# f16 halves for the attention denominators, and a new order of x and residual loads, in the first stage of a two-layer convolution kernel

## The chip, the cores and the metric

The kernel runs on one core of one Trainium2 chip. The metric is device time in microseconds (us) of one execution. Times are given as the median of several runs; a separate profiled execution gives the trace.

The core has five engines with queues of their own: TensorE (PE in the rows; its weight loads are PEld), VectorE (DVE), ScalarE (ACT), GpSimd (POOL) and SyncE (SP), which here issues all DMA transfers. They wait for one another on semaphores only.

## The reference, cut to what matters

Eight images of 256 channels and 64x64 pixels go through two layers. Layer 0 adds a linear attention over all pixels to its input, and layer 1 adds a 3x3 convolution.

```python
# layer 0
q, k, v = jnp.split(ms, 3, axis=-1)            # ms: 1x1 projection of group-normalised x, and its 5x5 aggregate
q, k = relu(q), relu(k)
v   = pad(v, 1.0)                              # one more column of ones
kv  = einsum('bgnd,bgne->bgde', k, v)
out = einsum('bgnd,bgde->bgne', q, kv)
out = out[..., :-1] / (out[..., -1:] + EPS)    # the last column is the denominator
x   = x + conv1x1(out, w_proj)
...
# layer 1
x   = x + (quantised 3x3 conv of groupnorm(x) + bias)
```

## The kernel before, in words

`build` runs three phases one after the other. `phase_direct` does the 1x1 projection of all images, stores the projected grids to DRAM for the second phase, and carries the attention over the 32 direct heads to the end (`x1a`, the residual sum). `phase_conv` makes the aggregated heads, `phase_out` their attention and layer 1. The change lies in `phase_direct` (and in one constant that `phase_out` uses too).

**Tiling.** An image has 4096 pixels, cut into NCH = 8 chunks of 512. Channels stand on partitions, in two halves (ct or t = 0, 1). The projection has six output tiles T = 0 to 5 of 128 channels: k and v of the first half of the heads, k and v of the second, q of the first and q of the second. One projection (`project(b, T, n)`) is six matmuls of 512 columns, since both x and the weights are split into f16 high and low parts (`XH`, `XL`, `wqh`, `wql`) and three of the four products are kept (`matmul_pairs`, lines 115 to 120). It lands in one of three PSUM banks, and ScalarE (`write_grid`, even projections) or VectorE (odd ones) copies it into a grid in SBUF (`G`), which SyncE stores. The q tiles 4 and 5 are also kept, relu applied, as f32 in `RF`.

**One image's body.** First tiles 0 to 2, 24 projections numbered i = 0 to 23; behind projection i, for i below 20, stands step i of `attend` for the *previous* image. Then the transposes and the k-v sums of tiles 0 and 1 (`pair`), tiles 3 and 4, a second `pair`, and tile 5. During tile 5 the *next* image's x is split into its halves. Images 1 to 6 run in a hardware loop (`Fori`), images 0 and 7 outside it, and the last image's `attend` runs alone at the end.

**The steps of `attend`** (chunk n, s = i // 2):
- TensorE: for even i `denominators(s)`, then `spread(s-1)`; for odd i `output(s-2)`. `denominators` (line 847) puts 128 pixels of `RF` as f32 weights against `DF`, 16 columns, eight times. `output` is twelve matmuls of 512 columns.
- VectorE: `reciprocals` (lines 669 to 673), `scale_q` (line 679), `add_x` (line 687), which adds the output of chunk n to the residual chunk in `XR[n % 2]`. From i = 4 to 19 it also takes one statistics instruction a step on the next image's x (line 583), four for each x load.
- ScalarE: `repeat_reciprocals` (line 495) and the high half of the scaled q (line 502). GpSimd: its low half (line 415).
- SyncE, one queue, in order: for odd i `store_o(s-2)` (line 273), which waits for `add_x`, then `load_xr(s)` (line 267), which waits until the store out of the same buffer `XR[s % 2]` has landed. `load_x` of the next image (line 244, 1 MB each, four of them) stands at i = 0, 2, 4, 6, and the grid store of tile 0 at i = 7, tile 1 at i = 15, tile 2 at i = 23. The grid store of tile 5 is the last of the body, just ahead of the next body's i = 0.

**The split of x.** `XH[:, 0]` is ScalarE's (`x_high`, line 455), `XL[:, 0]` VectorE's (`x_low`, line 619); GpSimd makes both halves for the second channel half (`split_x`, lines 422 and 426), all eight chunks one after the other from tile 5 on.

Of the kernel before, what the change touches and what calls it, by code (L numbers as in the profile page):

```python
# [23 lines left out]
NPIX = S * S  # L24
HEADS = 32
D = 8
# [68 lines left out]
def normalised_attention_tiles(sb, images):  # L95

    return dict(
        dsum=[sb(f"dsum{i}", [128, 128], f32) for i in range(2)],
        rden=[sb(f"rden{i}", [128, 128], f32) for i in range(2)],
        rdx=[sb(f"rdx{i}", [128, 8 * 128], f32) for i in range(2)],  # L100
        qf=[sb(f"qf{i}", [128, 2, CHUNK], f32) for i in range(2)],
        qhl=[sb(f"qhl{i}", [128, 2, 2, CHUNK], f16) for i in range(2)],
        BD=sb("BD", [128, 128], f32), BDT=sb("BDT", [128, 128], f32),
        KS=[sb(f"KS{i}", [128, 2, 4], f32) for i in range(images)],
        DF=[sb(f"DF{i}", [128, 2, 16], f32) for i in range(images)],
        WE=[sb(f"WE{i}", [128, 2, 2, 256], f16) for i in range(images)])
# [16 lines left out]
def phase_direct(nc, K):  # L123
# [4 lines left out]
    with ExitStack() as st:  # L128
# [17 lines left out]
        XR = [sb(f"XR{i}", [128, 2, CHUNK], f32) for i in range(2)]  # L146
        zero = sb("zero", [128, 1], f32)
# [17 lines left out]
        LINKS = 16  # L165
# [4 lines left out]
        const_in, const_done = signal("const_in", 4, 16), signal("const_done", 1)  # L170
# [7 lines left out]
        xn_done = [signal(f"xn_done{i}", NCH) for i in range(2)]  # L178
# [10 lines left out]
        df_ready = signal("df_ready", 2)  # L189
# [47 lines left out]
        with nc.Block() as block:  # L237
            @block.sync
            def _(sp):
# [68 lines left out]
                def attend(b, i):  # L308
                    s = i // 2
                    if i % 2 and s >= 2:  # L310
                        store_o(b, s - 2)
                    if i % 2 and s < NCH:
                        load_xr(b, s)

                def body(sp, b, attends, more):
                    if not attends:
                        for n in range(NCH // 2):
                            if more:
                                load_x(b + 1, n)
                            if n % 2:  # L320
                                store_kernels(1 + n // 2)
                        for T in range(2):
                            store_grid(b, T, first=True)
                            store_kernels(3 + T)
                        store_kernels(5)
                        store_grid(b, 2)
                    for i in range(3 * NCH) if attends else ():
                        if i < ATTEND:
                            attend(b - 1, i)
                        if more and i % 2 == 0 and i < NCH:  # L330
                            load_x(b + 1, i // 2)
# [14 lines left out]
            def _(pool):  # L346
# [71 lines left out]
                def split_x(b, n, low=True):  # L418

                    pool.wait_ge(xf_done.sem, xf_done.at(b, 2 * n + 1))  # L420
                    pool.wait_ge(p_full.sem, p_full.at(b - 1, 5 * NCH + n))
                    pool.tensor_tensor(XH[:, 1, cols(n)], X[:, 1, cols(n)], view(zero, 0, (0, CHUNK)), ALU.add)\  # L422
                        .then_inc(xn_done[1].sem, 1)
                    if low:
                        pool.wait_ge(xn_done[1].sem, xn_done[1].at(b, n))
# [14 lines left out]
            def _(act):  # L440
# [129 lines left out]
            def _(dve):  # L570
# [21 lines left out]
                def group_deviation(b):  # L592

                    dve.wait_ge(mean_full.sem, mean_full.at(b, 0))
                    link(nc.vector.tensor_copy(small[:, 0, :], bank[GN_BANK][:, 0:2]))
# [5 lines left out]
                def group_variance(b):  # L601
                    dve.wait_ge(var_full.sem, var_full.at(b, 0))
                    nc.vector.tensor_scalar(small[:, 3, :], bank[GN_BANK][:, 0:2], EPS_GN, None, ALU.add)\
# [13 lines left out]
                def x_low(b, n, ct):  # L617
                    dve.wait_ge(xn_done[ct].sem, xn_done[ct].at(b, n))
# [29 lines left out]
                def averages(b, t):  # L648
# [9 lines left out]
                    nc.vector.tensor_scalar(DF[:, t, :], K.headsel[:], KS[:, t, 1:2], None, ALU.mult)\  # L658
                        .then_inc(df_ready.sem, 1)
# [6 lines left out]
                def reciprocals(b, n):  # L666
                    dve.wait_ge(den_full.sem, den_full.at(b, n))
                    dve.wait_ge(rd_done.sem, rd_done.at(b, n - 2))
                    nc.vector.tensor_scalar(A["dsum"][n % 2][:], ps(("den", n))[:, 0:128], EPS_ATT * S0 * S0 / NPIX, None,
# [3 lines left out]
                    nc.vector.reciprocal(A["rden"][n % 2][:], A["dsum"][n % 2][:]).then_inc(rd_done.sem, 1)  # L673
# [16 lines left out]
                def first(dve):  # L690
# [11 lines left out]
                    nc.vector.tensor_scalar(K.gavg[:], K.mask8[:], 1.0 / D, None, ALU.mult).then_inc(const_done.sem, 1)  # L702
# [67 lines left out]
            def _(pe):  # L770
                def group_mean(b, alone=False):
# [3 lines left out]
                    nc.tensor.matmul(bank[GN_BANK][:, 0:2], K.gavg[:], view(N["aggr"], 0, (2, 2)),  # L775
                                     start=True, stop=True).then_inc(mean_full.sem, 1)

                def group_var(b):
                    pe.wait_ge(v2_ready.sem, v2_ready.at(b, 0))
                    nc.tensor.matmul(bank[GN_BANK][:, 0:2], K.gavg[:], small[:, 4, :],  # L780
# [66 lines left out]
                def denominators(b, n):  # L847
                    if n == 0:
                        pe.wait_ge(df_ready.sem, df_ready.at(b, 1))
                        pe.wait_ge(q_relu.sem, q_relu.at(b, 15))  # L850

                    if n == 0:
# [43 lines left out]
                def first(pe):  # L896
                    pe.wait_ge(const_done.sem, const_done.at(0, 0))
# [395 lines left out]
def phase_out(nc, K):  # L1293
# [4 lines left out]
    with ExitStack() as st:  # L1298
# [86 lines left out]
        with nc.Block() as block:  # L1385
# [199 lines left out]
            def _(dve):  # L1585
# [45 lines left out]
                def group_deviation(b):  # L1631

                    dve.wait_ge(mean_full.sem, mean_full.at(b, 0))
                    link(nc.vector.tensor_copy(small[:, 0, :], bank[GN_BANK][:, 0:2]))
# [5 lines left out]
                def group_variance(b):  # L1640
                    dve.wait_ge(var_full.sem, var_full.at(b, 0))
                    nc.vector.tensor_scalar(small[:, 3, :], bank[GN_BANK][:, 0:2], EPS_GN, None, ALU.add)\
# [118 lines left out]
            def _(pe):  # L1761
# [10 lines left out]
                def group_mean(b):  # L1772
                    pe.wait_ge(stats_done.sem, stats_done.at(b, 0))
                    nc.tensor.matmul(bank[GN_BANK][:, 0:2], K.gavg[:], view(N["aggr"], 0, (2, 2)),
                                     start=True, stop=True).then_inc(mean_full.sem, 1)

                def group_var(b):
                    pe.wait_ge(v2_ready.sem, v2_ready.at(b, 0))
                    nc.tensor.matmul(bank[GN_BANK][:, 0:2], K.gavg[:], small[:, 4, :],
# [107 lines left out]
def build(nc, NB, xp, wqkvT, dwf, pwT, wpT, w1T, b1, ident, mask, hsel, zsel, out, scratch=None, upto=3):  # L1887
# [11 lines left out]
    with ExitStack() as st:  # L1899
# [6 lines left out]
        K.gavg = sb("gavg", [128, 128], f32)  # L1906
# [57 lines left out]
```

## Time and profile before

| | us |
|---|---|
| median of three runs | 3099.45 (3088.97 to 3099.51) |
| the profiled execution | 3100.67 |
| its span, first to last instruction | 3098.9 |
| PE busy | 2875.3 (93%) |
| DVE busy | 2239.4 (72%) |
| ACT busy | 1476.2 (48%) |
| POOL busy | 1413.1 (46%) |
| `phase_direct` | 0 to about 1215 |

The busy time of PE is a union of modelled spans, so a stretch with 93% need not be at its peak. An engine's busy share is an average over phases with different limits; what a change is worth is read from the stage in which it lies, and there from what was waited for last.

### The profile page before, as it was taken

To read this page: it belongs to the slowest core of one execution; us is meant where nothing else is said; L and a number is where in the kernel's file an instruction comes from. 1 tells how busy PE (TensorE), PEld (TensorE's weight loads), DVE (VectorE), ACT (ScalarE), POOL (GpSimd) and SP (SyncE) were. 2 spreads that over 40 slices of the span, in tenths; PEclk is the share of its full clock that TensorE was granted. 3 is DMA by queue.
4 is the path that set the end of the run, shared out by engine and by line. 5 is a ranking of instruction groups with operands and counts; after the bars stand their busy time and mean duration, and the time that the engine had idled before them with its cause. 6 is when DMAs were issued, how large, how long until landed. Compare 5 with 4: busy or idle time off the path is not lost. (4 is left out here: it accounts for less than half of the span.)

```text
span 3098.9 us, 70753 instructions
## 1 busy us (share of the span) xinstructions
PE 2875.3 (93%) x28192; PEld 1902.3 (61%) x28192; DVE 2239.4 (72%) x3341; ACT 1476.2 (48%) x2166; POOL 1413.1 (46%) x907
## 2 busy tenths in 40 slices
PE   5999999999999996999999999999969999999999
PEld 2666565656566664777777777777744544554554
DVE  5665665657566645888898989888578777877773
ACT  5636454555545443565656565655434323332230
POOL 8423131314040403876776777766355434344340
PEclk9999999999999997999999999999979999999999
DMA  7684756666666537777777777777343433343331
GB/s 227 223 259 138 213 163 185 182 193 190 183 184 176 164 131 201 166 171 164 171 170 165 171 164 170 165 166 169 92 154 103 137 117 123 119 141 130 116 116 68
DMA packets 287995, 499.00 MB, mean 161 GB/s; under 512 B 16945, under 2 KB 192177, under 8 KB 275377
## 3 DMA queue, kind: packets, MB, share of 16 engines
q1 hardware_dynamic: 287664, 494.31, 58.0%
q8 instruction: 243, 3.98, 0.6%
q14 instruction: 88, 0.71, 0.1%
HBM read 268.67 MB, written 225.57 MB: 159 GB/s over the span
## 5 line engine op out<-in xcount | busy, mean ns | idle before, releaser
L1864 PE MATMUL bank<-o_XQ,o_w 128*128 128x512 f16 x2304 | 517.4, 383 | 4.2 <-POOL o_XQ L1487 3.9
L1091 POOL TENSOR_TENSOR c_Xq<-c_Pq,c_Xq 128x1088 f16<-128x1088 f32 x128 | 352.6, 2776 | 154.2 <-ACT c_Xq L1112 154.2
L1091 POOL TENSOR_TENSOR c_Xv<-c_Pv,c_Xv 128x1088 f16<-128x1088 f32 x128 | 346.6, 2738 | 128.5 <-ACT c_Xv L1112 128.5
L1864 PEld LDWEIGHTS bank<-o_XQ,o_w 128*128 128x128 f16 x2304 | 225.1, 98 | 273.8 <-issue 9.8
L415 POOL TENSOR_TENSOR d_qhl<-d_qf,d_qhl 128x512 f16<-128x512 f32 x128 | 145.6, 1159 | 368.1 <-ACT d_qhl L502 368.1
L118 PE MATMUL bank<-d_XH,d_wqh 128*128 128x512 f16 x768 | 292.8, 381 | 20.2 <-issue 10.3
L118 PE MATMUL bank<-c_W5k,c_Xk 128*128 128x128 f16 (+1 forms) x2048 | 277.2, 207 | 26.6 <-DVE c_Xk L1165 20.1
L1165 DVE TENSOR_TENSOR c_Xk<-c_Pk,c_Xk 128x1088 f16<-128x1088 f32 x128 | 298.6, 2334 | 0.1
L119 PE MATMUL bank<-d_XH,d_wql 128*128 128x512 f16 x768 | 292.8, 381 | 0.0
L120 PE MATMUL bank<-d_XL,d_wqh 128*128 128x512 f16 x768 | 292.6, 381 | 0.0
L118 PE MATMUL bank<-c_W5v,c_Xv 128*128 128x128 f16 (+1 forms) x2048 | 277.8, 207 | 14.7 <-issue 14.7
L422 POOL TENSOR_TENSOR d_XH<-d_X,d_zero 128x512 f16<-128x512 f32 x64 | 79.2, 1237 | 455.4 <-PE bank L120 450.4
L119 PE MATMUL bank<-c_W5v,c_Xv 128*128 128x128 f16 (+1 forms) x2048 | 274.3, 207 | 3.5 <-issue 3.5
L120 PE MATMUL bank<-c_W5v,c_Xv 128*128 128x128 f16 (+1 forms) x2048 | 271.0, 207 | 5.5 <-issue 5.5
L119 PE MATMUL bank<-c_W5k,c_Xk 128*128 128x128 f16 (+1 forms) x2048 | 273.8, 207 | 2.0 <-issue 2.0
L120 PE MATMUL bank<-c_W5k,c_Xk 128*128 128x128 f16 (+1 forms) x2048 | 270.2, 207 | 2.3 <-issue 2.3
L632 DVE COPY d_G<-bank 128x512 f32<-128x512 f32 x192 | 131.3, 684 | 156.3 <-PE bank L120 80.3
L1468 POOL TENSOR_TENSOR o_qhl<-o_qf,o_qhl 128x512 f16<-128x512 f32 x128 | 147.0, 1170 | 201.8 <-ACT o_qhl L1551 201.8
L470 ACT ACTIVATE d_G<-bank 128x512 f32<-128x512 f32 x192 | 114.7, 598 | 227.6 <-PE bank L120 227.2
L118 PEld LDWEIGHTS bank<-c_W5k,c_Xk 128*128 128x128 f16 x2048 | 197.3, 98 | 38.9 <-issue 27.8
L1733 DVE TENSOR_SCALAR o_CQ<-bank 128x512 f16<-128x512 f32 x128 | 88.2, 689 | 178.2 <-PE bank L1864 178.0
L1544 ACT ACTIVATE o_rdx<-o_rden 128x1024 f32<-128x1024 f32 x64 | 67.6, 1057 | 296.0 <-DVE o_rden L1691 296.0
(183 smaller groups left out, 8320.8 us busy)
## 6 DMA issues: line engine op xcount, KB each, us to landing
grids<-d_G SPq DMA_DIRECT2D x64, 1156.0 KB, 10.1
grids<-d_G SPq DMA_DIRECT2D x16, 2312.0 KB, 11.2
c_Pk<-grids SPq DMA_DIRECT2D x32, 1156.0 KB, 8.9
c_Pv<-grids SPq DMA_DIRECT2D x32, 1156.0 KB, 8.6
c_Pq<-grids SPq DMA_DIRECT2D x32, 1156.0 KB, 10.5
d_X<-xp SPq DMA_DIRECT2D x32, 1024.0 KB, 13.0
d_XR<-xp SPq DMA_DIRECT2D x64, 512.0 KB, 4.3
x1a<-d_XR SPq DMA_DIRECT2D x64, 512.0 KB, 6.0
```

The source lines that it names most:

```text
L118: nc.tensor.matmul(out, wh, mh, start=start, stop=False)
L119: nc.tensor.matmul(out, wl, mh, start=False, stop=False)
L120: return nc.tensor.matmul(out, wh, ml, start=False, stop=stop)
L415: pool.tensor_tensor(A["qhl"][n % 2][:, t, 1, :], A["qf"][n % 2][:, t, :], A["qhl"][n % 2][:, t, 0, :], ALU.subtract).then_inc(ql_done.sem, 1)
L422: pool.tensor_tensor(XH[:, 1, cols(n)], X[:, 1, cols(n)], view(zero, 0, (0, CHUNK)), ALU.add)\
L470: act.activation(view(G[T % 3], grid_offset(n), (GRID, 2), (GW, 16), (1, 16)), view(ps(("p", i)), 0, (256, 2), (16, 16), (1, 16)), ACT.Copy)\
L632: nc.vector.tensor_copy(view(G[T % 3], grid_offset(n), (GRID, 2), (GW, 16), (1, 16)), view(ps(("p", i)), 0, (256, 2), (16, 16), (1, 16)))\
L1091: pool.tensor_tensor(rows_of_blocks(kind, odd, i, 1), grid_rows(kind, odd, i), rows_of_blocks(kind, odd, i, 0), ALU.subtract).then_inc(spl ...
L1165: nc.vector.tensor_tensor(rows_of_blocks("k", odd, i, 1), grid_rows("k", odd, i), rows_of_blocks("k", odd, i, 0), ALU.subtract).then_inc(s ...
L1468: pool.tensor_tensor(A["qhl"][n % 2][:, t, 1, :], A["qf"][n % 2][:, t, :], A["qhl"][n % 2][:, t, 0, :], ALU.subtract).then_inc(ql_done.sem, 1)
L1733: nc.vector.tensor_scalar(CQ[i % 2][:], ps(("c", i))[:], F16MAX, -F16MAX, ALU.min, ALU.max)\
L1864: ins = nc.tensor.matmul(ps(("c", i))[:], w1[:, tap * 2 + kt, mt * 128:(mt + 1) * 128], view(XQ[par], kt * PADW * PADW + (8 * n + tap // 3 ...
```

## The change

1. **Denominators.** `RF` chunk n is split into two f16 tiles: ScalarE copies it to `RH[n % 2]` (`direct_q_high`), GpSimd subtracts to `RL[n % 2]` (`direct_q_low`), and `denominators` multiplies the pairs with `matmul_pairs` against `DM`, the f16 halves of `DF`: 24 f16 matmuls in place of 8 f32 ones (16 in the records). Chunks 0 and 1 are split during tile 5, chunk n from 2 on inside `attend`, once the denominators of chunk n - 2 have been read.
2. **The split of x** is spread out. ScalarE and VectorE leave chunks 6 and 7 to the steps i = 1 to 4 of the next body, and ScalarE now makes both high halves of them. GpSimd splits chunks 0 to 3 in tile 5 (with RL of 0 and 1 between), 4 and 5 at i = 0 and 1, and only the low half of 6 and 7 at i = 3 and 5.
3. **Loads.** Residual chunks 0 and 1 are loaded ahead of the grid store of tile 5, those of x at i = 0, 4, 8, 12.
4. **Small.** The constant `gavg` goes; the division by 8 is in the operations that read the group sums. `dsum` is one tile in this phase, and `BD`, `BDT` share memory with `dsum[0]`, `rden[1]`.

```diff
@@ phase_direct, sync
-                    if i % 2 and s < NCH:
+                    if i % 2 and 2 <= s < NCH:
                         load_xr(b, s)
...
-                        if more and i % 2 == 0 and i < NCH:
-                            load_x(b + 1, i // 2)
+                        if more and i % 4 == 0 and i < 2 * NCH:
+                            load_x(b + 1, i // 4)
...
                     for T in range(3, 6):
+                        if T == 5:
+                            for n in range(2):
+                                load_xr(b, n)
                         store_grid(b, T)
@@ gpsimd
+                def direct_q_low(b, n):
+
+                    pool.wait_ge(den_full.sem, den_full.at(b, n - 2))
+                    for t in range(2):
+                        pool.wait_ge(rs_high.sem, rs_high.at(b, 2 * n + t))
+                        pool.tensor_tensor(RL[n % 2][:, t, :], RF[:, t, cols(n)], RH[n % 2][:, t, :], ALU.subtract)\
+                            .then_inc(rs_low.sem, 1)
+
                 def attend(b, i):
                     n = i // 2 - 1
+                    if i % 2 == 0 and 2 <= i // 2 + 1 < NCH:
+                        direct_q_low(b, i // 2 + 1)
...
                     if attends:
                         for i in range(ATTEND):
                             attend(b - 1, i)
-                    if more:
-                        for n in range(NCH):
-                            split_x(b + 1, n)
+                            for n in range(INSIDE, NCH):
+                                if i == (0, 1, 3, 5)[n - INSIDE]:
+                                    split_x(b, n, high=n < EARLY)
+                    for t in range(2):
+                        if more:
+                            for n in range(INSIDE // 2):
+                                split_x(b + 1, t * INSIDE // 2 + n)
+                        direct_q_low(b, t)
@@ scalar
+                def direct_q_high(b, n):
+
+                    act.wait_ge(den_full.sem, den_full.at(b, n - 2))
+                    act.wait_ge(q_relu.sem, q_relu.at(b, NCH + n))
+                    for t in range(2):
+                        act.activation(RH[n % 2][:, t, :], RF[:, t, cols(n)], ACT.Copy).then_inc(rs_high.sem, 1)
+
+                def x_high_late(b, n):
+
+                    x_high(b, n)
+                    act.wait_ge(xf_done.sem, xf_done.at(b, 2 * n + 1))
+                    act.activation(XH[:, 1, cols(n)], X[:, 1, cols(n)], ACT.Copy).then_inc(xn_late.sem, 1)
...
+                    if i % 2 and 2 <= s + 2 < NCH:
+                        direct_q_high(b, s + 2)
...
+                        if attends and i in (1, 3):
+                            x_high_late(b, EARLY + i // 2)
...
-                        if more:
+                        if more and n < EARLY:
                             x_high(b + 1, n)
+                        if n in (3, 5):
+                            direct_q_high(b, n // 2 - 1)
@@ vector
+                    link(nc.vector.tensor_copy(DM[:, t, 0, :], DF[:, t, :]))
+                    nc.vector.tensor_tensor(DM[:, t, 1, :], DF[:, t, :], DM[:, t, 0, :], ALU.subtract)\
+                        .then_inc(dm_ready.sem, 1)
...
+                        if attends and i in (2, 4):
+                            x_low(b, EARLY + i // 2 - 1, 0)
...
-                        if more:
+                        if more and n < EARLY:
                             x_low(b + 1, n, 0)
@@ tensor
                 def denominators(b, n):
...
+                    pe.wait_ge(rs_low.sem, rs_low.at(b, 2 * n + 1))
                     for p4 in range(4):
                         for t in range(2):
                             c = (p4 * 2 + t) * 16
-                            ins = nc.tensor.matmul(ps(("den", n))[:, c:c + 16],
-                                                   view(RF, t * NPIX + n * CHUNK + p4 * 128, (1, 128)), DF[:, t, :],
-                                                   start=True, stop=True)
+                            q = [v[:, t, p4 * 128:(p4 + 1) * 128] for v in (RH[n % 2], RL[n % 2])]
+                            ins = matmul_pairs(nc, ps(("den", n))[:, c:c + 16], q, (DM[:, t, 0, :], DM[:, t, 1, :]), True, True)
```

EARLY is 6 and INSIDE is 4.

## Rows read from the trace of the kernel before

**Rows 1.** Windows: stretch, then busy us of each engine, PEclk, DMA share, GB/s.

```profile
581.90:659.30 77.40, 74.71 (x434) 45.50 (x435) 49.37 (x81) 24.13 (x36) 27.87 (x25) 0.98 0.78 234
1019.70:1092.40 72.70, 72.70 (x434) 45.12 (x434) 41.75 (x64) 25.25 (x40) 29.20 (x26) 1.00 0.70 213
```

**Rows 2.** Timeline, PE: start us, us, engine line op, what it waited for.

```profile
638.32 0.58 PE L118 MATMUL bank<-d_qhl,d_WE 128*128 128x512 f16 x1 [2.62 <-DVE d_XR L687]
638.70 0.63 PE L119 MATMUL bank<-d_qhl,d_WE 128*128 128x512 f16 x1
...
659.34 0.93 PE L818 MATMUL bank<-id,d_G 128*128 128x128 f32 x7
```

**Rows 3.** Timeline, SyncE's DMA issues in the stage at 581.9.

```profile
602.62 0.40 SPq L273 DMA_DIRECT2D x1a<-d_XR  x1
609.13 0.38 SPq L267 DMA_DIRECT2D d_XR<-xp  x1
609.82 0.37 SPq L244 DMA_DIRECT2D d_X<-xp  x1
...
618.05 0.37 SPq L267 DMA_DIRECT2D d_XR<-xp  x1
...
632.92 0.38 SPq L267 DMA_DIRECT2D d_XR<-xp  x1
...
638.92 0.37 SPq L267 DMA_DIRECT2D d_XR<-xp  x1
...
644.61 0.37 SPq L267 DMA_DIRECT2D d_XR<-xp  x1
...
650.36 0.37 SPq L267 DMA_DIRECT2D d_XR<-xp  x1
```

**Rows 4.** Timeline, DVE, tile 5 and the stage behind it.

```profile
574.22 2.49 DVE L619 TENSOR_TENSOR d_XL<-d_X,d_XH 128x512 f16<-128x512 f32 x2
...
583.25 0.92 DVE L619 TENSOR_TENSOR d_XL<-d_X,d_XH 128x512 f16<-128x512 f32 x1
...
599.95 0.69 DVE L583 BATCH_NORM_STATS2 d_stat<-d_X 128x6 f32<-128x512 f32 x1 [2.88 <-DMA d_X<-xp]
...
654.23 1.29 DVE L687 SCALAR_TENSOR_TENSOR d_XR<-bank,d_XR 128x512 f32<-128x512 f32 x2 [2.24 <-DMA d_XR<-xp]
```

**Rows 5.** Timeline, PE, the first projection and the first denominators.

```profile
581.89 0.39 PE L118 MATMUL bank<-d_XH,d_wqh 128*128 128x512 f16 x1 [1.33 <-DVE d_XL L619]
...
583.19 1.85 PE L859 MATMUL bank<-d_DF,d_RF 128*128 128x16 f32 x16
584.89 0.38 PE L118 MATMUL bank<-d_XH,d_wqh 128*128 128x512 f16 x1
```

**Rows 6.** Timeline, PE in the last phase: f16 denominators, spread, what follows.

```profile
2551.66 0.17 PE L118 MATMUL bank<-o_DM,o_QP 128*128 128x16 f16 x1
...
2552.26 1.07 PE L1821 MATMUL bank<-id,o_rdx 128*128 128x128 f32 x8
2553.17 0.27 PE L1765 MATMUL bank<-id,o_BD 128*128 128x128 f32 x1
```

**Rows 7.** Timeline, POOL, first, third and last operation of the split.

```profile
570.87 1.04 POOL L422 TENSOR_TENSOR d_XH<-d_X,d_zero 128x512 f16<-128x512 f32 x1 [68.24 <-PE bank L120]
...
573.11 1.49 POOL L422 TENSOR_TENSOR d_XH<-d_X,d_zero 128x512 f16<-128x512 f32 x1
...
590.73 1.16 POOL L426 TENSOR_TENSOR d_XL<-d_X,d_XH 128x512 f16<-128x512 f32 x1
```

**Rows 8.** Timeline, SyncE in the stage at 1019.7: store 0 and load 2.

```profile
1037.91 0.39 SPq L273 DMA_DIRECT2D x1a<-d_XR  x1
1040.69 0.37 SPq L267 DMA_DIRECT2D d_XR<-xp  x1
```

**Rows 9.** Timeline, SyncE in the stage at 434.6: loads 2 and 3.

```profile
461.38 0.38 SPq L267 DMA_DIRECT2D d_XR<-xp  x1
...
471.89 0.37 SPq L267 DMA_DIRECT2D d_XR<-xp  x1
```

More of the change, by code:

```diff
@@ L95, in normalised_attention_tiles @@
 def normalised_attention_tiles(sb, images):
+    dsum = [sb(f"dsum{i}", [128, 128], f32) for i in range(images)]
+    rden = [sb(f"rden{i}", [128, 128], f32) for i in range(2)]
+    BD, BDT = (dsum[0], rden[1]) if images == 1 else (sb("BD", [128, 128], f32), sb("BDT", [128, 128], f32))
     return dict(
-        dsum=[sb(f"dsum{i}", [128, 128], f32) for i in range(2)],
-        rden=[sb(f"rden{i}", [128, 128], f32) for i in range(2)],
+        dsum=dsum, rden=rden, BD=BD, BDT=BDT,
         rdx=[sb(f"rdx{i}", [128, 8 * 128], f32) for i in range(2)],
@@ L146, in phase_direct @@
         XR = [sb(f"XR{i}", [128, 2, CHUNK], f32) for i in range(2)]
+        RH = [sb(f"RH{i}", [128, 2, CHUNK], f16) for i in range(2)]
+        RL = [sb(f"RL{i}", [128, 2, CHUNK], f16) for i in range(2)]
+        DM = sb("DM", [128, 2, 2, 16], f16)
         zero = sb("zero", [128, 1], f32)
@@ L164, in phase_direct @@
         GN_BANK = 3
-        LINKS = 16
+        LINKS = 20
+        EARLY, INSIDE = 6, 4
         wp = sb("wp", [128, 2, 256], f32)
@@ L177, in phase_direct @@
         xf_done = signal("xf_done", 16)
-        xn_done = [signal(f"xn_done{i}", NCH) for i in range(2)]
+        xn_done = [signal(f"xn_done{i}", n) for i, n in enumerate((NCH, EARLY))]
+        xn_late = signal("xn_late", NCH - EARLY)
         xl_done = [signal(f"xl_done{i}", NCH) for i in range(2)]
@@ L188, in phase_direct @@
         we_full, we_high, we_low = signal("we_full", 2), signal("we_high", 2), signal("we_low", 2)
-        df_ready = signal("df_ready", 2)
+        dm_ready = signal("dm_ready", 2)
+        rs_high, rs_low = signal("rs_high", 16), signal("rs_low", 16)
         den_full, den_read, rd_done, rx_done = (signal(n, NCH) for n in ("den_full", "den_read", "rd_done", "rx_done"))
@@ L416, in attend, with high_done, split_x @@
                                                A["qhl"][n % 2][:, t, 0, :], ALU.subtract).then_inc(ql_done.sem, 1)
[L418 to L423, printed above, removed]
+                def high_done(n):
+                    return (xn_done[1], n) if n < EARLY else (xn_late, n - EARLY)
+                def split_x(b, n, high=True, low=True):
+                    done, i = high_done(n)
+                    if high:
+                        pool.wait_ge(xf_done.sem, xf_done.at(b, 2 * n + 1))
+                        pool.wait_ge(p_full.sem, p_full.at(b - 1, 5 * NCH + n))
+                        pool.tensor_tensor(XH[:, 1, cols(n)], X[:, 1, cols(n)], view(zero, 0, (0, CHUNK)), ALU.add)\
+                            .then_inc(done.sem, 1)
                     if low:
-                        pool.wait_ge(xn_done[1].sem, xn_done[1].at(b, n))
+                        pool.wait_ge(done.sem, done.at(b, i))
                         pool.tensor_tensor(XL[:, 1, cols(n)], X[:, 1, cols(n)], XH[:, 1, cols(n)], ALU.subtract)\
@@ L594, in group_deviation @@
                     dve.wait_ge(mean_full.sem, mean_full.at(b, 0))
-                    link(nc.vector.tensor_copy(small[:, 0, :], bank[GN_BANK][:, 0:2]))
+                    link(nc.vector.tensor_scalar(small[:, 0, :], bank[GN_BANK][:, 0:2], 1.0 / D, None, ALU.mult))
                     link(nc.vector.tensor_tensor(small[:, 1, :], view(N["aggr"], 0, (2, 2)), small[:, 0, :], ALU.subtract))
@@ L602, in group_variance @@
                     dve.wait_ge(var_full.sem, var_full.at(b, 0))
-                    nc.vector.tensor_scalar(small[:, 3, :], bank[GN_BANK][:, 0:2], EPS_GN, None, ALU.add)\
+                    nc.vector.tensor_scalar(small[:, 3, :], bank[GN_BANK][:, 0:2], 1.0 / D, EPS_GN, ALU.mult, ALU.add)\
                         .then_inc(var_ready.sem, 1)
@@ L617, in x_low @@
                 def x_low(b, n, ct):
-                    dve.wait_ge(xn_done[ct].sem, xn_done[ct].at(b, n))
+                    if ct and n >= EARLY:
+                        dve.wait_ge(xn_late.sem, xn_late.at(b, n - EARLY))
+                    else:
+                        dve.wait_ge(xn_done[ct].sem, xn_done[ct].at(b, n))
                     nc.vector.tensor_tensor(XL[:, ct, cols(n)], X[:, ct, cols(n)], XH[:, ct, cols(n)], ALU.subtract)\
@@ L774, in group_mean @@
                         pe.wait_ge(o_done.sem, o_done.at(b - 1, -2))
-                    nc.tensor.matmul(bank[GN_BANK][:, 0:2], K.gavg[:], view(N["aggr"], 0, (2, 2)),
+                    nc.tensor.matmul(bank[GN_BANK][:, 0:2], K.mask8[:], view(N["aggr"], 0, (2, 2)),
                                      start=True, stop=True).then_inc(mean_full.sem, 1)
@@ L779, in group_var @@
                     pe.wait_ge(v2_ready.sem, v2_ready.at(b, 0))
-                    nc.tensor.matmul(bank[GN_BANK][:, 0:2], K.gavg[:], small[:, 4, :],
+                    nc.tensor.matmul(bank[GN_BANK][:, 0:2], K.mask8[:], small[:, 4, :],
                                      start=True, stop=True).then_inc(var_full.sem, 1)
@@ L896, in first @@
                 def first(pe):
-                    pe.wait_ge(const_done.sem, const_done.at(0, 0))
+                    pe.wait_ge(const_in.sem, const_in.at(0, 3))
                     pe.wait_ge(w_low.sem, w_low.at(0, 1))
@@ L1633, in group_deviation @@
                     dve.wait_ge(mean_full.sem, mean_full.at(b, 0))
-                    link(nc.vector.tensor_copy(small[:, 0, :], bank[GN_BANK][:, 0:2]))
+                    link(nc.vector.tensor_scalar(small[:, 0, :], bank[GN_BANK][:, 0:2], 1.0 / D, None, ALU.mult))
                     link(nc.vector.tensor_tensor(small[:, 1, :], view(N["aggr"], 0, (2, 2)), small[:, 0, :], ALU.subtract))
@@ L1641, in group_variance @@
                     dve.wait_ge(var_full.sem, var_full.at(b, 0))
-                    nc.vector.tensor_scalar(small[:, 3, :], bank[GN_BANK][:, 0:2], EPS_GN, None, ALU.add)\
+                    nc.vector.tensor_scalar(small[:, 3, :], bank[GN_BANK][:, 0:2], 1.0 / D, EPS_GN, ALU.mult, ALU.add)\
                         .then_inc(var_ready.sem, 1)
@@ L1773, in group_mean @@
                     pe.wait_ge(stats_done.sem, stats_done.at(b, 0))
-                    nc.tensor.matmul(bank[GN_BANK][:, 0:2], K.gavg[:], view(N["aggr"], 0, (2, 2)),
+                    nc.tensor.matmul(bank[GN_BANK][:, 0:2], K.mask8[:], view(N["aggr"], 0, (2, 2)),
                                      start=True, stop=True).then_inc(mean_full.sem, 1)
@@ L1778, in group_var @@
                     pe.wait_ge(v2_ready.sem, v2_ready.at(b, 0))
-                    nc.tensor.matmul(bank[GN_BANK][:, 0:2], K.gavg[:], small[:, 4, :],
+                    nc.tensor.matmul(bank[GN_BANK][:, 0:2], K.mask8[:], small[:, 4, :],
                                      start=True, stop=True).then_inc(var_full.sem, 1)
@@ L1905, in build @@
         K.mask8 = sb("mask8", [128, 128], f32)
-        K.gavg = sb("gavg", [128, 128], f32)
         K.headsel = sb("headsel", [128, 16], f32)
```

17 lines of the change are left out of this document (6 added, 11 removed).

## The prediction

> **What bounds the kernel now.** I read the windows by stage first, then the timeline of each engine in one stage. The change lives in the first phase (0 to 1215 us). In seven stretches of it TensorE works on the first three projection tiles of one image (24 projections of 1.30 us [rows 5]) and, between them, on the attention of the image before. I call such a stretch a shared stage. The one I work with is 581.9 to 659.3, 77.4 us; in the seventh, 1019.7 to 1092.4, no next x is loaded and the same PE work takes 72.7 us with PE busy throughout [rows 1]. So 4.7 us of the 77.4 are a wait. Where it ends: PE stands 2.62 us until VectorE has added a residual chunk, at 638.32, and then runs at half clock for a while, its matmuls of 512 columns recorded at 0.58 to 0.63 us instead of 0.38 [rows 2, 5]. Behind VectorE is the DMA queue. SyncE must see the store of chunk n land before it loads residual chunk n+2 into the same buffer, so stores and loads form one serial chain: store 0 is issued at 602.62, and loads 2 to 7 at 609.13, 618.05, 632.92, 638.92, 644.61 and 650.36 [rows 3]. VectorE's wait for load 7 ends at 654.23, and PE leaves the stage at 659.34 [rows 2, 4]: the last load to land plus 5.1 us sets the end, not PE.
>
> **The denominators.** 16 f32 matmuls take from 583.19 to 584.89, 1.70 us a chunk [rows 5]. The last phase of the kernel has the replacement, 24 f16 matmuls of 16 columns with 128x128 weights: 2551.66 to 2552.26, 0.60 us [rows 6]. So 1.10 us a chunk, 8.8 us an image, 70 us over eight images is taken from PE. That is the most that this part can bring, and it arrives only where PE sets the end.
>
> **What it adds.** GpSimd (POOL in the rows) gets two f32 subtracts (RL) a chunk. A subtract like it takes 1.16 us alone and 1.49 beside a two-input subtract of VectorE, which itself goes from 0.92 to 1.25 (two in 2.49) [rows 4, 7]; with gaps I count 2.25 or 3.0 us for two. ScalarE gets two copies of 0.6 us a chunk; it was busy 24 of the 77.4 us [rows 1], so they hide. In tile 5 they push ScalarE's last grid write about 1 to 2 us, but VectorE drops two subtracts of 1.25 there, and the two arrive together as before: 0, at worst 0.5. VectorE's extra small operations for DM stand behind waits in tiles 3 and 5: 0. The constant that is no longer made shortens the start by 0.3 at most.
>
> **GpSimd's new order**, from split 0 at 570.87, when PE's first tile-5 projection has ended [rows 7]: split 0 ends 573.1, split 1 576.1, RL 0 579.7, split 2 582.3, split 3 584.8, RL 1 587.1, split 4 589.6, split 5 591.8, RL 2 594.1, q low half 0 596.4, low half of x 6 597.5, RL 3 599.8, q 1 602.1, low half of x 7 603.2. Before, the same engine had finished all of x by 591.9 [rows 7]. PE, stepped beside this from 581.9 (projection 1.30, denominators 0.60, spread 0.91 as in the last phase [rows 6], output 2.59, which is two projections' worth of matmuls), waits 0.8 us for RL 1, 2.9 for RL 2 and 0.9 for x 7: 4.6 us. From the seventh step on GpSimd needs 4.5 us a chunk against PE's 6.7 and is ahead. PE alone would thus take 72.7 - 8.8 + 4.6 = 68.5 us. The 1.33 us ahead of the first projection [rows 5] is the loop's turn (all engines turn there, five times) and stays.
>
> **The chain of stores and loads, again by the stage at 581.9.**
> - Store 0 waits for VectorE, which waits for x load 0 (its statistics start at 599.95 after 2.88 us of waiting [rows 4]). That load is still behind the tile-5 grid store. PE's output 0 would end at 599.6. Unchanged, 602.6 to 603.
> - Store 0 to load 2 was 6.51 us, because three x loads and two residual loads were ahead of it. Residual loads 0 and 1 now run in tile 5, where the queue is empty, and only x 0 and x 1 stand ahead. With nothing ahead the pair is 2.78 apart [rows 8]: minus 3.6.
> - Load 2 to load 3 was 8.92 with x load 3 between them, 5.7 where nothing is between (638.92, 644.61, 650.36) [rows 3]: minus 3.2. Store 1 is then ready about 608.3 (output 1 ends 607.2), so no more than this is got.
> - Load 3 to load 4 was 14.87, with the grid store of tile 0 inside. x load 2 is now issued behind that store and ahead of store 2: plus 3 (bounds 0, if it moves beside the store, and 4.8).
> - Load 5 to load 6 was 5.69. x load 3 now lies there: plus 3.4. The bounds are the same slot as it was at 609.13, 8.92 - 5.69 = 3.2, and the longest of the six stages that have one, 461.38 to 471.89, 10.51 - 5.69 = 4.8 [rows 3, 9]; I take a value near this stage's own.
> Sum: -3.6 - 3.2 + 3.0 + 3.4 = -0.4 us, and with store 0 up to 0.4 later, about 0 to -0.4. Load 4 comes some 4 us sooner and PE's wait at the sixth output is no longer (PE would be there at 631.4, the residual chunk at 633.9), but load 7 lands at the same time as before, and the stage ends 5.1 us behind it. The 8.8 us turn into waits. Six such stages: -2.
>
> **Where the gain is kept.** The seventh shared stage has no x loads. Its chain then is faster than PE, so PE sets it: 8.8 - 4.6 = 4.2 us. After 1159 the last image's attention runs alone; PE needs 1.70 + 0.91 + 2.59 = 5.20 us a chunk there [rows 5, 6]. That falls to 4.1, but GpSimd needs 4.5 and the store-load round 5.7 once stores queue behind loads, so I take 4 of the 8.8 (bounds 2 and 7). Sum: -2 - 4.2 - 4 - 0.3 = -10.5 us. The profiled execution took 3100.67 us (span 3098.9); less 10.5 that is 3090.2. The three runs' median is 3099.45, 1.2 below it, their lowest 3088.97. I give 3090. About 0.5% (15 us) is what a measurement can tell from no change.
>
> **Rivals.**
> - *The x loads cost the chain little.* x 2 moves beside the grid store (0 instead of 3) and x 3 costs 2.4: minus 4 a stage more, 24 in all, 3066 us. For it: the DMA engines are busy 0.78 of the stage, so there is room [rows 1]; against it: x load 3 did cost the chain 3.2 and 4.8 us in the slots shown [rows 3, 9]. 0.25.
> - *Nothing in the queue binds and PE's saving shows.* 77.4 - 68.5 = 8.9, six times, plus 8.5: 3039 us. Against it stands the serial chain. 0.07.
> - *GpSimd becomes the bound (slower).* If its operations up to q 1 go at 1.5 us instead of a mean of 1.26, 25 of them, because VectorE's subtracts for x 6 and 7 and the residual work now meet them, q 1 is ready near 608.7, store 1 4.3 us later, and the chain 3.8; six stages +23, the gain of the seventh gone, the last image's kept: 3119 us. It is slower than before from a mean of 1.33 us on, and by over 0.5% from about 1.45. For it: in tile 5 GpSimd's operations did go at 1.49 [rows 7]; against: two-input subtracts of VectorE ran beside them then, and there are fewer now. 0.15, half of it over 0.5%.
> - *The f16 matmuls aren't shorter here*, or PE falls to half clock at each of its new waits (2.9 us; twelve matmuls behind the one at 638.32 took 4.1 instead of 2.6): both hide behind the chain in six stages, about 3096. 0.08.
> On the third rival the Trainium skill (SBUF — State Buffer, Who interferes with whom) says more than the rows do: an operation of VectorE with two SBUF inputs and a reading one of GpSimd take one port as a lock, and the loser waits for the whole instruction. The rows show a third of that, 0.33 us a piece; by the page some four new meetings would hold GpSimd 2.4 us longer, and the total would be near 3102.
>
> **Chances.** Forecast 0.45 (own range 3082 to 3100), the rivals 0.25, 0.07, 0.15, 0.08. Faster by over 0.5%: 0.25 + 0.07 + 0.06 of the forecast's fast edge = 0.38. Slower: half of the third rival and 0.05 of the others' slow edge, 0.12. Within: 0.50. The range takes in the first rival and most of the third: 3062 to 3110.
>
> **What would show it.** Denominators that take 0.60 us up to the next matmul; VectorE's residual waits gone for chunk 0 and 1; load 2 about 3 us behind store 0; load 4 near 47 us into the stage (51 before) and load 6 at 62; shared stages still 76 to 78 us long, the seventh 68 to 69. Stages near 73 would make the first rival right; GpSimd's new subtracts ending PE's waits past the seventh step, the third. I am wrong if the last residual load no longer ends the stage.

## The result, and the profile after

| | before | after |
|---|---|---|
| median, us | 3096.74 (six runs) | 3114.82 (six runs, 3111.20 to 3124.56) |
| profiled execution, its span | 3100.67, 3098.9 | 3116.76, 3114.6 |
| `phase_direct` ends | 1215.7 | 1227.7 |
| PE busy | 2875.3 (93%) | 2831.9 (91%) |

The ratio is 1.006, 95% interval 1.004 to 1.0079: slower, by 18 us. The forecast was 3090 us, its range 3062 to 3110. The time is outside the range and on the side that had a chance of 0.12.

PE is busy 43 us less, and the kernel is longer. Of the 15.7 us between the two spans 12.0 are in `phase_direct`; the rest is in the two phases behind it, whose code is the same but for the constant `gavg`. The second phase took 1020 to 1031 us over all the kernels below and 1025 and 1027 us in these two, so I take the rest as scatter. The windows of the stage at 592.97 (the same image as the one at 581.9 before) and of the seventh stage answer to [rows 1]; the columns are as there.

```profile
592.97:673.18 80.21, 69.75 (x499) 36.45 (x499) 49.17 (x81) 32.18 (x52) 42.73 (x38) 0.94 0.74 220
1037.58:1107.46 69.88, 64.34 (x497) 35.36 (x498) 42.45 (x64) 34.01 (x57) 44.97 (x40) 1.00 0.62 196
```

The shared stage has grown from 77.4 to 80.2 us although PE is busy 5 us less in it. The seventh, without x loads, has shrunk from 72.7 to 69.9. So the loss sits where x loads are. All six stages with them, and the seventh, us:

| stage | 1 | 2 | 3 | 4 | 5 | 6 | 7 |
|---|---|---|---|---|---|---|---|
| before | 74.1 | 77.6 | 78.2 | 77.4 | 76.6 | 77.7 | 72.6 |
| after | 78.6 | 79.5 | 80.1 | 80.2 | 78.5 | 78.8 | 69.9 |

**SyncE in the fourth stage**, the timeline that answers to [rows 3]:

```profile
612.78 0.40 SPq L280 DMA_DIRECT2D x1a<-d_XR  x1
617.81 0.38 SPq L274 DMA_DIRECT2D d_XR<-xp  x1
620.31 0.40 SPq L280 DMA_DIRECT2D x1a<-d_XR  x1
623.22 0.37 SPq L274 DMA_DIRECT2D d_XR<-xp  x1
623.91 1.32 SPq L267 DMA_DIRECT2D grids<-d_G  x2
625.55 2.17 SPq L251 DMA_DIRECT2D d_X<-xp  x1
627.89 1.14 SPq L280 DMA_DIRECT2D x1a<-d_XR  x1
640.50 0.37 SPq L274 DMA_DIRECT2D d_XR<-xp  x1
641.05 0.40 SPq L280 DMA_DIRECT2D x1a<-d_XR  x1
645.88 0.37 SPq L274 DMA_DIRECT2D d_XR<-xp  x1
646.57 1.20 SPq L251 DMA_DIRECT2D d_X<-xp  x1
647.95 0.40 SPq L280 DMA_DIRECT2D x1a<-d_XR  x1
657.20 0.37 SPq L274 DMA_DIRECT2D d_XR<-xp  x1
...
662.88 0.37 SPq L274 DMA_DIRECT2D d_XR<-xp  x1
```

Read the L274 rows, residual loads 2 to 7. Loads 2 to 5 come sooner in the stage than before, load 5 at 52.9 us instead of 57.0. Then x load 3 (L251 at 646.57) is ahead of store 4 (647.95), load 6 has to wait for that store, and the lead is gone: load 6 at 64.2 against 62.7, load 7 at 69.9 against 68.5.

**What waits for it.** VectorE (first three rows) and PE (the last three), timelines, answering to [rows 4] and [rows 2]:

```profile
655.79 0.69 DVE L632 BATCH_NORM_STATS2 d_stat<-d_X 128x6 f32<-128x512 f32 x1 [2.70 <-DMA d_X<-xp]
...
661.47 1.29 DVE L741 SCALAR_TENSOR_TENSOR d_XR<-bank,d_XR 128x512 f32<-128x512 f32 x2 [4.39 <-DMA d_XR<-xp]
...
666.85 1.46 DVE L741 SCALAR_TENSOR_TENSOR d_XR<-bank,d_XR 128x512 f32<-128x512 f32 x2 [2.31 <-DMA d_XR<-xp]
```

```profile
662.30 0.58 PE L119 MATMUL bank<-d_qhl,d_WE 128*128 128x512 f16 x1 [5.36 <-DVE d_XR L741]
662.68 0.63 PE L120 MATMUL bank<-d_qhl,d_WE 128*128 128x512 f16 x1
...
673.18 1.04 PE L873 MATMUL bank<-id,d_G 128*128 128x128 f32 x8
```

The first row shows x load 3 landed (655.8, 9.2 us after its issue), the second residual load 6, the third load 7. PE now stands twice for a residual chunk: 1.74 us at the sixth output (2.62 before), and 5.36 us at the eighth, where it did not wait before. Behind this it runs at half clock again (0.58 and 0.63 us a matmul; the granted clock is 0.50 from 662.88 to 666.80). It leaves the stage 6.3 us behind the landing of load 7 (the end of VectorE's wait for it, 666.85), not 5.1.

### The profile page after: what moved, and what is told of

It reads as the page before. It is cut to its first block and busy times, and to the rows that moved or that the text cites. A ratio compares the mean times of both kernels' runs of the same rounds, so it can differ in the third digit from the quotient of the medians.

```text
span 3114.6 us, 72248 instructions
## 1 busy us (share of the span) xinstructions
PE 2831.9 (91%) x28704; PEld 1831.8 (59%) x28704; DVE 2239.7 (72%) x3372; ACT 1545.6 (50%) x2308; POOL 1535.6 (49%) x1021
## 5 line engine op out<-in xcount | busy, mean ns | idle before, releaser
L447 POOL TENSOR_TENSOR d_XH<-d_X,d_zero 128x512 f16<-128x512 f32 x50 | 58.4, 1168 | 489.2 <-PE bank L121 484.7
L684 DVE COPY d_G<-bank 128x512 f32<-128x512 f32 x192 | 131.3, 684 | 162.4 <-PE bank L121 81.3
## 6 DMA issues: line engine op xcount, KB each, us to landing
d_X<-xp SPq DMA_DIRECT2D x32, 1024.0 KB, 12.9
```

Source lines behind the costliest of these rows:

```text
L684: nc.vector.tensor_copy(view(G[T % 3], grid_offset(n), (GRID, 2), (GW, 16), (1, 16)), view(ps(("p", i)), 0, (256, 2), (16, 16), (1, 16)))\
```

## The experiments

Two theories. **L**: the x loads, now inside the chain of stores and loads, lengthen it by more than the early residual loads shorten it. **G**: GpSimd's added subtracts and the later tile 5 are what costs. The runs below were made on three chips: x_back, loads_back, loads_only and three_before on one, where before took 3111.7 us; three_after, three_x_back, three_norl and x_last_two on the next (before 3103.9); x_short and x_half on the third (before 3100.9). All ratios are to before on the same chip. The changed kernel itself was timed only beside the six runs of before in the table above (3096.74), and the only trace of before is the one shown, so a stage length set against it compares across chips. It matters most for the first chip: behind `phase_direct` its four kernels take what the others take (1885 to 1889 us, the others 1883 to 1890), so the 3111.7 us of before there must lie in `phase_direct`, by an estimate from these numbers some 7 us more than in the trace shown, about 1 us a stage.

### Undoing one half or the other

**x_back**: the changed kernel with the x loads where they had been.

```diff
-                        if more and i % 4 == 0 and i < 2 * NCH:
-                            load_x(b + 1, i // 4)
+                        if more and i % 2 == 0 and i < NCH:
+                            load_x(b + 1, i // 2)
```

> The changed kernel with the x loads back at i = 0, 2, 4, 6; residual chunks 0 and 1 stay early, denominators and split as changed. Theory L (the x loads that now stand between later residual loads lengthen the serial chain of stores and loads): load 5 to load 6, 11.3 us in the changed kernel, goes back to 5.7, load 3 to load 4 from 17.3 to 14.9, load 2 to load 3 from 5.4 to about 9; the last residual load is issued near 65.5 us into a shared stage (69.9 changed, 68.5 before), shared stages fall from 79.4 to about 74.7, and the time to about 3115 - 6 x 4.7 = 3087 us. Theory G (GpSimd's added subtracts and the longer tile 5 are what costs): stages stay at 78 to 80 us and the time near 3110.

Measured 0.9924 (0.9899 to 0.9949), 3087.64 us, `phase_direct` to 1200.0, shared stages 73.0 to 77.1. The slot from load 5 to load 6 is 5.1 to 5.9 us again. Two lines of the change are worth 1.4% of the time by the two ratios, 0.9% (27 us) by the two times, in the wrong direction, and without them it is a gain.

**loads_back**: both moves of loads undone, only the denominators and the split of x left.

```diff
-                    if i % 2 and 2 <= s < NCH:
+                    if i % 2 and s < NCH:
...
-                        if T == 5:
-                            for n in range(2):
-                                load_xr(b, n)
```

> Both load moves undone, denominators and the spread split of x kept. Theory L: the chain is that of the kernel before, the last residual load lands near 72.4 us into the stage, shared stages 77.5 us; the seventh stage and the last image keep their gain of 3 and 2 us, tile 5 costs 0.7 more each time: about 3096 us, no difference from before. Theory G: still slower than before, near 3110.

Measured 0.9976 (0.9961 to 0.9992), shared stages 76.3 to 77.4, seventh 69.9. The cheaper denominators hardly shorten the six stages (74.1 to 78.2 before), only the seventh and the last image's attention; the chain holds the rest. Between loads_back (3103.74 us) and x_back (3087.64), on one chip, stand only the early loads of residual chunks 0 and 1: they gain 16 us.

**loads_only**: the kernel before with both moves of loads.

> The kernel before with both load moves and nothing else: f32 denominators, GpSimd's work as before. Theory L: slower than before by itself, load 5 to load 6 near 10 to 11 us instead of 5.7, last residual load landing at 74 us or later, stages 79 to 80 us, about 3097 + 6 x 2 = 3109 us. Theory G: no slower than before, 3097 or less, since GpSimd has nothing added.

Measured 1.002 (1.0004 to 1.0037), shared stages 76.9 to 81.3, PE's wait at the eighth output 2.4 to 4.8 us. There is a loss without a single operation of GpSimd added, which speaks against G. But it is 8 us against before on the same chip, where theory L had 12 and the changed kernel lost 18; the changed kernel was not run on this chip, and what makes up the rest is open. Tile 5 takes 12.5 to 12.9 us here as before, and 13.2 to 13.6 in both kernels with the new split: that 0.7 us is the split's.

### Taking the chain away

**three_before**: the kernel before with a third residual buffer, so that load n+2 waits for store n-1.

```diff
-        XR = [sb(f"XR{i}", [128, 2, CHUNK], f32) for i in range(2)]
+        XR = [sb(f"XR{i}", [128, 2, CHUNK], f32) for i in range(3)]
```

and each `n % 2`, `n // 2` of its signals by 3.

> The kernel before with a third residual buffer: residual load n waits for the store of chunk n - 3 instead of n - 2, nothing else changed. If the serial chain of stores and loads sets the end of the shared stages, as both the prediction and theory L say, PE's wait of 2 to 3.6 us at the sixth output goes, and stages 2 to 6 fall from 77.5 to about 73 us, the time from 3097 to about 3074 us. If it was the transfers' own rate that held the stage, nothing moves: 3097.

Measured 0.9888 (0.9862 to 0.9914). The fourth stage's window:

```profile
573.03:646.15 73.12, 73.05 (x434) 45.18 (x435) 49.52 (x81) 24.16 (x36) 27.52 (x24) 1.00 0.91 270
```

All six stages are 73.12 or 73.13 us, PE busy in all of it; the DMA engines move 270 GB/s, where they moved 234 [rows 1]. So what held the stages was one transfer waiting for another, not what the DMA engines can carry.

**three_after**: the changed kernel with the third buffer (the scaled q is written over its own chunk of `RF`, which makes room).

> The changed kernel with a third residual buffer, so that residual load n+2 no longer waits for store n (room for it: the scaled q is written over its chunk of RF instead of buffers of its own). Theory L (the chain of stores and loads took back what the cheaper denominators gave): with the chain off the path the shared stages fall from 78.5-80.2 to about 70, that of the seventh stage (69.9), which has no x loads; the waits of TensorE on residual adds are gone; the time is about 1.5% under that of the kernel before (about 3050 us where that takes 3097), and some 26 us under the kernel before with a third buffer. Theory G (GpSimd's subtracts and the later tile 5 cost what they save): the shared stages end near 73 us and the time is no better than the kernel before with a third buffer (0.989 of before).

Measured 0.9835 (0.982 to 0.985), 3055.16 us; `phase_direct` ends at 1169.1, and the shared stages are 69.6 to 71.1 us. The forecast was 1.5%, and G's bound of 73 us and 0.989 is excluded. It is faster than both kernels of this case, by 1.6% than before and by about 2% than the changed one (1.9% by the times, 2.2% by the ratios, on two chips). The view of waits over the first phase (what waited for what: us, times, longest), first of the changed kernel, then of this one:

```profile
DVE d_XR L741 <- DMA d_XR<-xp: 69.0, 22, 4.5
...
PE bank L119 <- DVE d_XR L741: 38.0, 12, 5.4
...
PE bank L119 <- POOL d_RL L424: 16.3, 9, 2.9
```

```profile
PE bank L119 <- POOL d_RL L424: 12.6, 9, 2.9
...
DVE d_XR L741 <- DMA d_XR<-xp: 9.8, 10, 1.3
```

The 38 us in which PE waited for residual chunks are gone altogether; most of what PE waits for `RL` has stayed (12.6 of 16.3 us).

**three_x_back**: the same with the x loads back at i = 0, 2, 4, 6.

> The changed kernel with the third residual buffer and the x loads back at every second projection. Theory L: with three residual buffers the place of the x loads is off the path, so the same as the changed kernel with a third buffer within 0.3%. Rival: x loads also contend with GpSimd or the grid stores, and their place still shows as over 0.5%.

Measured 0.9841 (0.9824 to 0.9858): the place of the x loads, worth 0.9 to 1.4% with two buffers, shows nothing with three (the intervals overlap). The loads cost through the chain alone.

### GpSimd's own share

**three_norl**: three_after with the subtracts for `RL` cut to 8 columns from the third chunk on.

```diff
-                        pool.tensor_tensor(RL[n % 2][:, t, :], RF[:, t, cols(n)], RH[n % 2][:, t, :], ALU.subtract)\
+                        w = CHUNK if n < 2 else 8
+                        pool.tensor_tensor(RL[n % 2][:, t, :w], RF[:, t, n * CHUNK:n * CHUNK + w], RH[n % 2][:, t, :w],
+                                           ALU.subtract)\
```

> The changed kernel with the third residual buffer, and GpSimd's subtracts for the low halves of raw q cut to 8 columns from the third chunk on, with the same signals (leaves out most of the low half of these chunks). Measures GpSimd's own share where the chain of loads binds nothing: TensorE waits 1.7 and 2.9 us for these halves at the second and third denominators in the seventh stage of the changed kernel. Theory L with GpSimd as predicted: about 4 us less in each of eight stages than with the full subtracts (shared stages near 66, time some 30 us less). Theory G strong (GpSimd's queue also delays tile 5 and the x split): more than 50 us less.

Measured 0.9801 (0.9782 to 0.982), a span 17.1 us shorter than three_after's, where I had expected 30. The wait for GpSimd goes, and in the six stages another is behind it. PE's row in the fourth:

```profile
572.97 1.96 PE L930 MATMUL bank<-id,d_rdx 128*128 128x128 f32 x8 [3.31 <-DVE d_RF L735]
```

PE is held there by the scaled q of VectorE instead, so the stages are 67.9 to 70.1 us. So 17 us is what the subtracts of chunks 2 to 7 cost with three buffers. Those of chunks 0 and 1 and the new order of the split are still in, and are not priced by this run. In the changed kernel some of the 17 us must lie behind the chain; how many was not measured.

### What an x load costs in the chain

**x_last_two**: the changed kernel with x load 3 beside x load 2, behind the grid store of tile 0.

```diff
-                        if more and i % 4 == 0 and i < 2 * NCH:
-                            load_x(b + 1, i // 4)
+                        for j, place in enumerate((0, 4, 8, 8)):
+                            if more and i == place:
+                                load_x(b + 1, j)
```

> The changed kernel with the fourth x load moved from behind residual load 5 to just behind the third (both loads behind the grid store of tile 0). If the slot between residual loads 5 and 6 is what was mis-sized (an x load there costs 5.6-6 us, two x loads in the slot from load 3 to 4 cost 2.7-3 us each): slot 5 to 6 returns from 10-12 to about 5.4 us, slot 3 to 4 grows by about 3, residual load 7 lands about 71 instead of 73.9 into the stage, shared stages 76.5-77.5 instead of 78.5-80.2, time about 15 us less than the changed kernel (about 1.001 of before). If an x load costs the chain the same wherever it stands: load 7 lands where it did, within 1 us of the changed kernel's stages and time (1.006).

Measured 1.0043 (1.003 to 1.0057), between the two expectations and nearer the second: it can't be told from the changed kernel's 1.006 (1.004 to 1.0079). SyncE in the fourth stage (589.65):

```profile
620.72 0.37 SPq L274 DMA_DIRECT2D d_XR<-xp  x1
...
623.04 3.90 SPq L251 DMA_DIRECT2D d_X<-xp  x2
...
642.27 0.37 SPq L274 DMA_DIRECT2D d_XR<-xp  x1
...
648.07 0.37 SPq L274 DMA_DIRECT2D d_XR<-xp  x1
...
653.30 0.37 SPq L274 DMA_DIRECT2D d_XR<-xp  x1
```

Load 5 to 6 is 5.2 us again, as expected. But load 3 to 4 is 21.55 instead of 17.28: the second x load costs 4.3 there, not 3. PE's wait moves to the sixth output (5.7 to 6.5 us), and load 7 lands 72.1 to 75.3 us into the stage, as in the changed kernel (73.3 to 74.7). Neither of the two places tried inside the chain was cheap.

**x_short** and **x_half**: the changed kernel with x load 3 cut from 1024 columns to 64, and to 512.

```diff
-                            load_x(b + 1, i // 4)
+                            load_x(b + 1, i // 4, 64 if i == 12 else 2 * CHUNK)
```

(512 for 64 in x_half; `load_x` moves so many columns.)

> The changed kernel with its fourth x load (in the slot between residual loads 5 and 6) cut from 1024 to 64 columns of each half; the rest of that x stays that of the image loaded first (leaves out that part of the input). Theory by bytes (slot 5 to 6 moves 2 MB in 11.3 us as it moves 1 MB in 5.7, so 1 MB costs 5.6): the slot is 6.0 us, residual load 7 lands near 68.7 us into the stage, shared stages 74 to 75 long, six times some 5 us less than the changed kernel, about 0.995 to 0.997 of before. Theory by place (what costs is that a transfer is issued between load and store there, its queueing or the wait of VectorE's statistics for it): the slot stays over 8.5 us and the stages over 77.

> The same cut to 512 columns of each half, half the bytes (leaves out the other half of that load). By bytes: slot 5 to 6 is 5.7 + 2.8 = 8.5 us, load 7 lands near 71.2, shared stages 76.5 to 77.5, about 1.000 to 1.002 of before. By place: as the full load, slot over 10 and stages 78.5 to 80.

Measured 0.9956 (0.9941 to 0.9971) and 1.0036 (1.0022 to 1.005). The slot from load 5 to load 6 in the fourth stage is 5.8 us with 64 columns, 9.0 with 512, 11.3 with 1024. By bytes I had expected 6.0 and 8.5. The price goes with the bytes, then, though not in proportion: in the fourth stage x_half's slot is 3.2 us over x_short's, for 448 columns, and the changed kernel's 2.4 over x_half's, for 512. It is not that of one more transfer in the queue, which x_short has too. Nor is it that of VectorE's wait for x load 3: that wait ends at 655.79 in the changed kernel, when store 4, the last thing that load 6 waits for, has long been issued (647.95). The stages are 73.8 to 75.6 us in x_short, near the 74 to 75 expected, and 77.5 to 79.0 in x_half, over the 76.5 to 77.5 expected, as its ratio is over the expected 1.000 to 1.002: load 3 to 4 too was longer there (18.6 us in the fourth stage, against 17.3). The two ran on one chip, so the 23 us between them are the price of the 448 columns that x_half moves more.

The windows of that slot, load 5 to load 6, in the fourth stage of x_short and of x_half:

```profile
636.20:641.98 5.78, 5.78 (x25) 2.71 (x23) 5.62 (x10) 2.67 (x4) 2.28 (x2) 0.70 0.62 196
...
646.34:655.29 8.95, 8.95 (x40) 4.27 (x39) 8.43 (x14) 3.85 (x6) 3.15 (x3) 0.83 0.54 178
```

And with the full x load 3, and the slot behind it without one, in the changed kernel:

```profile
645.88:657.20 11.32, 11.03 (x55) 5.12 (x52) 8.46 (x14) 4.39 (x7) 4.55 (x4) 1.00 0.63 187
657.20:662.88 5.68, 0.57 (x2) 0.28 (x3) 1.41 (x3) 0.00 (x0) 0.00 (x0) 0.82 0.64 186
```

A slot with a residual load and a store (1 MB) and one with an x load too (2 MB) run at the same rate, 186 and 187 GB/s. In the kernel before, x load 3 lay between loads 2 and 3:

```profile
609.13:618.05 8.92, 8.92 (x60) 6.16 (x60) 5.66 (x10) 2.82 (x5) 2.28 (x2) 1.00 0.73 235
644.61:650.36 5.75, 5.75 (x29) 2.65 (x27) 4.42 (x8) 1.51 (x3) 2.27 (x2) 1.00 0.58 182
461.38:471.89 10.51, 10.51 (x73) 7.50 (x73) 6.72 (x12) 3.31 (x5) 2.27 (x2) 1.00 0.63 200
```

There the 2 MB went at 235 and 200 GB/s. Why they went faster is open. The new work of GpSimd and ScalarE is not needed for the slow pace, as the fourth stage of loads_only, which has none of it, shows in the same slot:

```profile
642.71:654.09 11.38, 11.38 (x59) 5.61 (x56) 8.46 (x14) 4.55 (x7) 4.55 (x4) 1.00 0.58 184
```

Over its six stages that slot took 9.5 to 11.4 us.

## Why the prediction was wrong, point by point

**The step that failed** is "Load 5 to load 6 was 5.69. x load 3 now lies there: plus 3.4", with bounds 3.2 and 4.8. In the fourth stage it was 5.6 and in all six 4.6 to 6.4 (slots of 10.3 to 12.1 us). The mechanism is the one named; the size was taken from a slot that ran at 235 GB/s, and the new one runs at 187. The rows that had it were at hand: 1 MB in 5.75 us at 182 GB/s is the pace of a slot late in the stage, and one more MB at that pace is 5.8 us, over my upper bound. In stages 2 to 6 the term is 2.2 us a stage too small on the mean, 11 us of the 13 to 14 by which the forecast missed these images. The chain's terms in the fourth stage:

| us | predicted | measured |
|---|---|---|
| store 0 into the stage | unchanged to +0.4 | -0.9 |
| store 0 to load 2 | -3.6 | -1.5 |
| load 2 to 3 | -3.2 | -3.5 |
| load 3 to 4 | +3.0 | +2.4 |
| load 4 to 5 | 0 | -0.6 |
| load 5 to 6 | +3.4 | +5.6 |
| load 7 | -0.4 to 0 | +1.4 |

Store 0 to load 2 is 3.5 or 3.6 us in four of the six stages (2.9 to 5.0 in all), so -3.0 is the usual gain. Load 4 came at 47.5 us into the stage, where I had 47. Load 7 is later by 0.8 to 1.8 us in stages 2 to 6. That alone is some 7 us over five stages against the 1 to 2 I had as a gain.

**The end of the stage.** "The stage ends 5.1 us behind it" was 5.2 to 6.3 in stages 2 to 6, against 4.9 to 5.4 before. With x load 3 ahead of it load 6 is late as well; PE waits 5.4 us, and at half clock it still has the eighth output to finish when load 7 lands. I had asked only for the last load. It is half a us a stage on the mean.

**The first stage** was 4.4 us longer, which the working for one later stage could not show. Its store 0 was issued 18.9 us into the stage before, earlier than in the others, and is now at 21.2. PE waits 1.66 and 2.86 us for `RL` ahead of it, which is part of it and not all: in x_short, with the same two waits (1.66 and 2.87), store 0 was at 19.95. The slot from load 5 to load 6 grew by 4.65 us there too (5.64 to 10.29). I took one stage for six.

**Tile 5**, "0, at worst 0.5", was 0.4 to 1.0 us longer in the first five images. The wait ahead of the first projection is 1.99 us in the fourth stage, 1.33 before [rows 5]. By loads_back and loads_only it is the split's; which operation of it was not tried.

**What held.** The denominators take 0.60 us (594.27 to 594.88, the first of the rows below to the last). PE waited for `RL` about as forecast in the seventh stage, 2.88 us at the third denominators and 1.68 (0.8 predicted) at the second; in the fourth, for which it had been worked out, it waited only at the third, 1.60 us. The seventh stage gave 2.8 us (4.2 predicted; waits of 5.5 in place of 4.6 are most of the difference), the last image 2.4 (4 predicted, bounds 2 and 7).

```profile
594.27 0.17 PE L119 MATMUL bank<-d_DM,d_RH 128*128 128x16 f16 x1
...
594.88 0.38 PE L119 MATMUL bank<-d_XH,d_wqh 128*128 128x512 f16 x1
```

The sum, from the starts of the stages: up to the first +0.7; the first image +5.4 (stage and tile 5 together); images 2 to 6 +11.8; the seventh -3.5; the last -2.4: 12.0 us. I had about -2 for the 17.2 of the first six.

**The rivals.** The cheap x loads (3066) and the free queue (3039) fell with the result, and with loads_only, where PE waits for residual chunks in all six stages. GpSimd as the bound had 3119 us, near the measured time, but by another mechanism: it wanted store 1 4 us later, and store 1 came sooner (27.3 us into the stage, 28.5 before). After the seventh step PE waits nowhere for `RL` or the low half of q in the fourth stage, and three_norl prices the subtracts of six of the eight chunks at 17 us with no chain to hide them. The Trainium skill's rule cited there (SBUF — State Buffer, Who interferes with whom), a lock for the whole instruction, is not borne out by the timeline of GpSimd in the changed kernel. A pair of `RL` subtracts takes 2.72 us in tile 5, beside VectorE's subtracts, and 2.27 where VectorE waits:

```profile
587.03 2.72 POOL L424 TENSOR_TENSOR d_RL<-d_RF,d_RH 128x512 f16<-128x512 f32 x2 [0.46 <-ACT d_RH L533]
...
594.94 2.27 POOL L424 TENSOR_TENSOR d_RL<-d_RF,d_RH 128x512 f16<-128x512 f32 x2
```

By some 0.2 us an operation, not by a whole one, the two engines disturb one another here, and 3102 us by that rule had the wrong cause too.

## What to carry to other kernels

Price a transfer that moves into a serial chain by its bytes at the pace that the chain has in *that* slot, not by a difference taken from another one; and keep large loads in the part of a loop where the chain has not begun (x_back). Work out each kind of stage by itself, the first one too, and ask what is late when the last wait but one moves. Where a saving disappears behind such a chain, one more buffer (here 4 KB a partition) can be worth more than the order of the queue: it gave 1.1% without the change, and 1.6% with it, where the cheaper denominators come through; the best order tried with two buffers, x_back, gave 0.8%.

## What was not expected of the hardware

- The same three transfers, a residual load, a 1 MB x load and a 0.5 MB store, one behind the other in one queue, took 8.7 to 10.5 us early in the stage and 10.3 to 12.1 late in it (235 and 200 against 187 GB/s in the rows above). GpSimd was busy 0.40 of the late slot and 0.26 and 0.22 of the early ones; in loads_only, where it has none of the new work, the late slot was as slow (11.38 us in the fourth stage). The cause is open.
- With the third buffer the DMA engines moved 270 GB/s over the whole fourth stage, at a busy share of 0.91, where the same stage before had 234 GB/s and 0.78; the slots late in the chain ran at 182 to 187 GB/s and a share of 0.58 to 0.64. One buffer more, so that a load need not wait for the store just ahead of it, was enough for that.
